# One program behind the setup, and x2 rows that carry the node's inverse root degree

## The diff under test

There is one block behind the setup. The functions that held the blocks now return a program for each engine, and each engine runs its programs one after another; waits stand where a block's end was relied on. The column and row numbers that POOL made at the head of the third block are made in the setup.

The output tensor has 132 columns, of which the host takes 128. Layer 0 uses the same memory as a table of 128 columns. The third pass writes rows of 132: behind x2 four copies of the node's inverse root degree, which DVE copies from `inv_root`; that tile is loaded by one DMA (and a second for the last block) from `dis_tab` in the second pass, runs of 8 values. Row gathers and scatters of layer 1 move 132 columns, and the target's degree is read from the gathered row. The 200 gathers for `dst` are gone. x and x2 have buffers of their own: three and three up to block 24, then six and six, and three x blocks are loaded ahead.

```diff
-    DEG_1 = 96
-    DEG_2 = 256
-    DEEP, WIDER = 12, 24
+    XN, WIDER = 3, 24
-    table = out
+    table = out.rearrange("n w -> (n w)")[0:ROWS * D].rearrange("(n d) -> n d", d=D)
+    beyond = out.rearrange("n w -> (n w)")[ROWS * D:ROWS * W].rearrange("(p f) -> p f", p=P)
...
+                        for lo in range(0, beyond.shape[1], zeros.shape[1]):
+                            n = min(zeros.shape[1], beyond.shape[1] - lo)
+                            sp.dma_start(beyond[:, lo:lo + n], zeros[:, 0:n]).then_inc(emptied, 16)
...
-                        for u in range(RN):
-                            sp.wait_ge(n_out[u], 16 * ((NBIG - u + RN - 1) // RN))
+                    sp.wait_ge(s_pay, PLACED)
+                    sp.wait_ge(g_msg, NG)
...
-            for q in range(lo, hi):
-                n, t = divmod(q, NTILE)
-                ends = (dst_i, src_i)[n]
+            for t in range(lo, hi):
                 pool.indirect_dma_start(
-                    out=flat(norm[n])[:, t:t + 1], out_offset=None, in_=dis_tab[:, :],
-                    in_offset=bass.IndirectOffsetOnAxis(ap=flat(ends)[:, t:t + 1], axis=0)).then_inc(
-                        d_got if q < 2 * NTILE - LATE_TILES else d_late, 16)
+                    out=flat(norm)[:, t:t + 1], out_offset=None, in_=dis_tab[:, :],
+                    in_offset=bass.IndirectOffsetOnAxis(ap=flat(src_i)[:, t:t + 1], axis=0)).then_inc(
+                        d_got if t < NTILE - LATE_TILES else d_late, 16)
...
+            def gpsimd_program(pool):
+                pool.wait_ge(n_landed, NBIG)
                 for g in range(EARLY, NS):
...
-                    gather_degrees(pool, EACH * (NS - FILL - 1), DEG_1)
+                gather_degrees(pool, EACH * (NS - FILL - 1), NTILE - LATE_TILES)
...
+                dve.wait_ge(n_h, 2 * NBIG)
+                dve.wait_ge(s_pay, PLACED)
...
+                sp.wait_ge(p1_tp, NB)
+                for u in range(XN):
                     load_x(sp, u)
+                sp.wait_ge(s_landed, NS)
+                sp.dma_start(inv_root[:, 0:NB - 1, :], dis_tab[0:(NB - 1) * BN, :].rearrange("(k p c) a -> p k (c a)", p=P, c=C)).then_inc(columns, 16)
+                sp.dma_start(inv_root[:, NB - 1, :], dis_tab[TAIL:N, :].rearrange("(p c) a -> p (c a)", c=C)).then_inc(columns, 16)
...
+                act.wait_ge(bn_chain, 6)
                 steps(act, NB, B, relu, 2)
...
+                def load(k):
+                    if k < WIDER + XN:
+                        sp.wait_ge(p3_x2, k - XN + 1)
+                    elif k < WIDER + B:
+                        sp.wait_ge(p3_out[k % B], 16 * (k // B))
+                    else:
+                        sp.wait_ge(p3_x2, k - B + 1)
                     load_x(sp, k)
...
-                    while stored <= k - (LAG if k < WIDER + B else DEEP // 2):
+                    while stored <= k - (XN if k < WIDER + XN else B):
...
-                    gather_degrees(pool, DEG_2, FIRST_LATE)
+                pool.wait_ge(top_row, 6)
...
-                                out=msgs[:, g, j * D:(j + 1) * D], out_offset=None, in_=out[:, :],
+                            out=edge_rows[:, g * J + j, :], out_offset=None, in_=out[:, :],
...
-                                in_=flat(msgs)[:, (g * G2 + j) * D:(g * G2 + j + 1) * D], in_offset=None, compute_op=ALU.add).then_inc(t_sent[g % 2], 16)
+                            in_=edge_rows[:, g * G2 + j, :], in_offset=None, compute_op=ALU.add).then_inc(t_sent[g % 2], 16)
...
+                    dve.wait_ge(p3_xin[k % B], 16 * (k // B + 1))
+                    if XN <= k < WIDER:
+                        dve.wait_ge(p3_out[(k - XN) % B], 16 * ((k - XN) // B + 1))
+                    if k >= WIDER + B:
+                        dve.wait_ge(p3_out[k % B], 16 * (k // B))
+                    dve.tensor_copy(x2_rows(k)[:, :, D:W], inv_root[:, k, :].rearrange("p (c a) -> p c a", a=1).broadcast_to((P, C, W - D)))
+                    dve.tensor_tensor(x2_rows(k)[:, :, 0:D], psum[2 + k % 2][:, :].rearrange("p (c d) -> p c d", c=C),
+                                      x_rows(k).rearrange("p (c d) -> p c d", c=C), ALU.add).then_inc(p3_x2, 1)
...
+                    dve.tensor_tensor(norm[:, k, :], norm[:, k, :], edge_rows[:, k * J:(k + 1) * J, D], ALU.mult).then_inc(m_norm, 1)
+                    dve.wait_ge(m_norm, k + 1)
...
+                act.wait_ge(p2_y, NB)
                 relu1(0, 0)
+                bn_square_root(act, 1)
+                act.wait_ge(bn_chain, 12)
                 steps(act, NB, B, step, 2)
...
+        with nc.Block() as block:
+            @block.sync
+            def _(sp):
+                ln_sp(sp)
+                d1_sp(sp)
+                p2_sp(sp)
+                p3_sp(sp)
```

More of the change, by code:

```diff
@@ L142, in preln_gin_then_gcn @@
         dst_k = sb("dst_k", [P, NG, J])
-        norm = ring("norm", 2, [P, NG, J])
+        norm = sb("norm", [P, NG, J])
         w1 = sb("w1", [D, D])
@@ new lines, in tensor_program, with features @@
+                def tensor_program(pe):
+                    def features(g):
+                        u = g % RN
+                        if not g > GFULL:
+                            pe.wait_ge(g_ea[u], 16 * (g // RN + 1) + (16 if g == GFULL else 0))
+                        wait(pe, g_tc, g - EP + 1)
+                        nc.tensor.transpose(eaT_p[g % EP], flat(ea[u]), ident[:, :]).then_inc(g_tp, 1)
+                        wait(pe, g_er, g - EP + 1)
+                        nc.tensor.matmul(ef_p[g % EP], ones[0:1, :], beB[0:1, :], start=True, stop=False)
+                        pe.wait_ge(g_tc, g + 1)
+                        nc.tensor.matmul(ef_p[g % EP], eaT[g % EP][:, :], WeB[:, :], start=False, stop=True).then_inc(g_ef, 1)
+                    for k in range(NG):
+                        features(k)
+                        if k == 1:
+                            pe.wait_ge(top_max, 1)
+                            nc.tensor.transpose(psum[3][0:EARLY, 0:P], top[:, :], ident[:, :]).then_inc(top_turned, 1)
+                        if k == 2:
+                            pe.wait_ge(top_max, 2)
+                            nc.tensor.transpose(psum[3][0:1, BANK:BANK + EARLY], peak[:, :], ident[0:EARLY, 0:EARLY]).then_inc(top_turned, 1)
+                        g = early_at(k - 2)
+                        if g is not None:
+                            if g == 0:
+                                pe.wait_ge(top_row, 1)
+                            sums(pe, g, same_e, psum[3], 1)
@@ new lines, in sync_program, with load_y, load, store @@
+            def sync_program(sp):
+                def load_y(k):
+                    if not in_sbuf(k % B):
+                        sp.wait_ge(p3_z1, k - B + 1)
+                        load_y1(sp, y1_in, k // B, k % B)
+                def load(k):
+                    if k < WIDER + XN:
+                        sp.wait_ge(p3_x2, k - XN + 1)
+                    elif k < WIDER + B:
+                        sp.wait_ge(p3_out[k % B], 16 * (k // B))
+                    else:
+                        sp.wait_ge(p3_x2, k - B + 1)
+                    load_x(sp, k)
+                def store(k):
+                    sp.wait_ge(p3_x2, k + 1)
+                    lo = SEEN if tail(k) else 0
+                    sp.dma_start(node_rows(out, k, lo), x2_rows(k)[lo:P].rearrange("p c w -> p (c w)")).then_inc(p3_out[k % B], 16)
+                def landed(k):
+                    sp.wait_ge(p3_out[k % B], 16 * (k // B + 1))
+                    sp.sem_inc(p3_landed, 1)
+                def keys(g):
+                    n = E - LASTM * G2 * P if g == LASTM else G2 * P
+                    wait(sp, t_same_, G2 * (g - 1))
+                    sp.dma_start(keyT[g % 2][:, 0:n], src[G2 * P * g:G2 * P * g + n].rearrange(
+                        "(a e) -> a e", a=1).broadcast_to((P, n))).then_inc(s_kin[g % 2], 16)
+                stored, seen_landed, turned_in = 0, 0, B
+                for k in range(XN, NB):
+                    while turned_in <= min(k + (2 if k < WIDER + XN else 0), NB - 1):
+                        load_y(turned_in)
+                        turned_in += 1
+                    load(k)
+                    while stored <= k - (XN if k < WIDER + XN else B):
+                        store(stored)
+                        stored += 1
+                    while seen_landed < stored - 3:
+                        landed(seen_landed)
+                        seen_landed += 1
+                for k in range(stored, NB):
+                    store(k)
+                keys(0)
+                for k in range(seen_landed, NB):
+                    landed(k)
+                for g in range(1, NM):
+                    keys(g)
```

1424 lines of the change are left out of this document (685 added, 739 removed).

## The computation

```python
h = relu(layernorm(x))
msg = h[src] + relu(edge_attr @ We + be)
y = (1 + epsilon) * h + segment_sum(msg, dst)
z = relu(batchnorm(y @ W1 + b1));  z = relu(batchnorm(z @ W2 + b2))
x2 = x + z
h2 = relu(layernorm(x2))
deg = segment_sum(1, src);  dis = where(deg > 0, rsqrt(deg), 0)
out = x2 + segment_sum(dis[src] * dis[dst] * h2[dst], src) @ Wl.T + bl
```

## Baseline

| | us |
|---|---|
| median of 3 runs (2074.31 to 2075.08) | 2074.68 |
| profiled execution | 2081.39 |
| its span | 2079.7 |
| PE, DVE, ACT, POOL busy | 1442.4, 1261.4, 1193.1, 1455.3 |

### Profiler output for the unedited kernel

The page is one execution under the profiler, slowest core; times in us unless marked ns, Lnnn a source line. Parts: engine busy times, 40 slices in busy tenths (PEclk is TensorE's granted clock), DMA queues, the critical chain, the costliest instruction groups (busy, mean ns, idle before and its releaser), DMA issues. The chain is left out here.

```text
span 2079.7 us, 26021 instructions
## 1 busy us (share of the span) xinstructions
PE 1442.4 (69%) x7006; PEld 918.2 (44%) x7006; DVE 1261.4 (61%) x4038; ACT 1193.1 (57%) x1994; POOL 1455.3 (70%) x1224
## 2 busy tenths in 40 slices
PE   4555655549979989970899477877775988885120
PEld 1122332226667555540344144444444888884120
DVE  6899989836685444450677444544447999994000
ACT  4888989959934667660677256655554444442000
POOL 6776765546667566567677777777677788888876
PEclk9976666669989999995999789999996999997555
DMA  7999999833448999990666269999995444443333
GB/s 227 332 330 319 334 305 297 259 77 59 66 92 220 327 333 318 329 302 4 228 206 203 91 233 375 400 405 405 406 406 202 68 69 70 71 71 30 30 31 29
DMA packets 213196, 444.93 MB, mean 214 GB/s; under 512 B 64140, under 2 KB 116502, under 8 KB 206826
## 3 DMA queue, kind: packets, MB, share of 16 engines
q1 hardware_dynamic: 128148, 390.58, 51.5%
q0 software_dynamic: 83200, 52.71, 18.1%
q10 hardware_dynamic: 1728, 0.27, 0.1%
HBM read 279.10 MB, written 164.33 MB: 213 GB/s over the span
## 5 line engine op out<-in xcount | busy, mean ns | idle before, releaser
L186 POOL DMA_INDIRECT out_dram<-big,s_dest_ x200 | 324.2, 1621 | 215.5 <-DMA out_dram<-big,s_dest_ 135.6
L1185 POOL DMA_INDIRECT out_dram<-big,s_dest_ x200 | 331.0, 1655 | 75.3 <-issue 62.2
L1350 PE MATMUL psum<-work,w 128*128 128x512 f32 x392 | 205.1, 649 | 113.6 <-ACT work L1299 113.6
L466 POOL DMA_INDIRECT big<-in_x_dram,src_i x200 | 197.8, 989 | 84.4 <-issue 64.1
L1169 POOL DMA_INDIRECT big<-out_dram,dst_i x200 | 204.9, 1025 | 69.0 <-issue 55.6
L580 ACT ACTIVATE big<-n_x,n_nm,n_rs 128x128 f32<-128x128 f32 x592 | 231.6, 482 | 34.4 <-issue 34.4
L691 POOL DMA_INDIRECT norm<-inv_sqrt_degree,src_i x200 | 200.2, 1001 | 69.3 <-issue 62.4
L691 POOL DMA_INDIRECT norm<-inv_sqrt_degree,dst_i x200 | 191.2, 956 | 73.7 <-issue 60.3
L1195 DVE TENSOR_SCALAR work<-work,cols 128x1024 f32<-128x1024 f32 x98 | 75.4, 770 | 218.4 <-ACT work L1307 218.4
L624 PE MATMUL psum<-WeB,g_eaT 128*128 128x512 f32 x100 | 92.4, 1022 | 153.5 <-ACT g_eaT L587 153.5
L945 PE MATMUL psum<-work,w 128*128 128x512 f32 x392 | 184.4, 593 | 0.2 <-ACT work L983 0.2
(11 more groups left out here) (176 smaller groups left out, 3191.4 us busy)
## 6 DMA issues: line engine op xcount, KB each, us to landing
work<-y_feature_major SPq DMA_DIRECT2D x132, 512.0 KB, 5.7
rows<-out_dram SPq DMA_DIRECT2D x98, 512.0 KB, 6.1
out_dram<-big SPq DMA_DIRECT2D x48, 1024.0 KB, 8.3
n_x<-in_x_dram SPq DMA_DIRECT2D x74, 512.0 KB, 5.9
y_feature_major<-work SPq DMA_DIRECT2D x66, 512.0 KB, 5.0
rows<-in_x_dram SPq DMA_DIRECT2D x62, 512.0 KB, 12.2
out_dram<-rows SPq DMA_DIRECT2D x61, 512.0 KB, 9.2
big<-in_x_dram SPq DMA_DIRECT2D x60, 512.0 KB, 8.3
```

The lines of the kernel that those rows point to most:

```text
L186: pool.indirect_dma_start(out=table[:, :], out_offset=bass.IndirectOffsetOnAxis(ap=dest[:, t:t + 1], axis=0), in_=flat(msgs)[:, t * D:(t + ...
L466: pool.indirect_dma_start(out=msgs[:, g, j * D:(j + 1) * D], out_offset=None, in_=x[:, :], in_offset=bass.IndirectOffsetOnAxis(ap=src_i[:, ...
L1185: pool.indirect_dma_start(out=out[:, :], out_offset=bass.IndirectOffsetOnAxis(ap=dest[:, g * G2 + j:g * G2 + j + 1], axis=0), in_=flat(msg ...
L1350: m = nc.tensor.matmul(psum[u % 2][:, h * BANK:(h + 1) * BANK], w2[:, :], feats[u % 2][:, h * BANK:(h + 1) * BANK], start=True, stop=True)
```

## Timing with the edit

New time over old: 0.967, so faster.

The changed kernel takes **2007.8 us** (median of 4 runs, 2003.6 to 2009.7) where the kernel before takes 2074.9: ratio 0.967, 95% interval 0.964 to 0.969. The forecast was 2020.7, its range 1992 to 2068. The medians differ by 67.1.

The account below looks back on a forecast made before the run. Stages with own limits, two dead stretches held by POOL's gathers, a POOL-bound end. Terms -58 - 33 - 2.5 + 18 + 15 + 3 + 3.5 = -54 us off the median 2074.68 gave 2020.7 us, range 1992 to 2068.

Parts of the forecast that it names:

- One block, -58 and -33: Between passes: without block ends, second pass starts behind first batch norm (-58 us), third pass's second relu behind second (-33 us).
- Degree gathers, 0: 200 of 400 POOL degree gathers go; worth 0, since row gathers had ended before the first payload was there.
- the cover's failure: Before the second layer's scatters: the 0 fails only if gathers end more than some 30 us after the third pass.
- Columns, +18: Second pass: load of 12544 32-byte runs delays y block 6; stall 7 to 22 us, taken +18, ends 0 and +40.
- Rival (a): Columns hide beside the x loads and the third pass does not grow: 1993 us; chance 0.08.
- rival (c): Columns cost what POOL's single-value gathers cost, 9.8 ns each: stall 116 us, 2119 us in all, slower; chance 0.07.
- Third pass, +15: Third pass, priced by bytes: 5.2 MB added at 384 GB/s, +13.5; taken +15 us, ends +8 and +35.
- Three-deep rings: Third pass, first 24 blocks: rings of three and three buffers instead of six shared ones may cost 0 to 10 us.
- my estimate for rows that start off a multiple of 256 B: Third pass, 528 B rows: by the skill's page, +10 us for the gathers and +2 for half of the stores.
- Scatters, +3: Tail: scatter issue unchanged; an extra multiply and wait per weighing, landings perhaps 0.1 us longer; +3 us (0 to +6).
- Setup and layer norm, +1: Start to first scatter behind layer norm: setup +3.5 us (zeroing stores, iotas), saved iotas and barrier -2.5 us.
- The signs named: PE idle at most some 12 us around batch norms; third pass 380-395 us, DMA 0.99; first scatter 38-40 us after DVE's last add.

## Afterwards

### Why the prediction was right or wrong

**One block, -58 and -33: the size right, the cause half.** Both holds went by the microsecond, and it is true that POOL's gathers, not the block, made them: the block's own end costs 0.5 us at the first place and some 4.4 at the second, where the first relu is not put ahead. But that alone is worth 0 at the end of the kernel (ratio 1.000).

**Degree gathers, 0: the step that failed.** I wrote that row gathers had ended before the first payload was there and were not what it waited for. Literally so: they end at 1612.7, the payload at 1616.69. But the scatter starts when the last gather has landed too, and 4.95 us of idle time stands in that very row, while landing took about 5.0 to 5.7 us from the last gather's end where POOL was late. The two paths tied. A path with no slack is worth 0 to shorten, and it also caps what shortening the other is worth. I had set the cover's failure at gathers that end more than 30 us after the third pass; in the earlier trace rows they already ended 34 us after it. With 326 gathers left behind the scatters, the 91 us would have come to 0. The sum came out because the change does both, and that is luck: for one program alone my steps would have given some 90 us, and it gives none.

**Columns, +18: too dear.** The mechanism was there, a stall for y of block 6, of 4 us in the profiled execution. Second passes with the one load took 182.9 to 187.7 us from first relu to square root, those without it or with it split 178.8 to 179.5: 3.4 to 8.9 us. The term was mis-sized by the price of a run: the earlier trace rows has small packets beside large ones and nothing that forces them to be the limit, so 2.25 ns was an upper bound and I took it as the likely value; it measures 0.64. By the Trainium skill ("DMA: Bandwidth & Descriptors", section "Queues, rings and completion order") the y loads would have waited in the ring; the trace shows them not issued at all until 943.34, so this case does not test the rule. Rival (a) had 0 for this, rival (c) 116.

**Third pass, +15: half.** +7.6: bytes rose by 4.1 MB, not 5.2, and the rate from 384 to 387 GB/s. The 3000 packets under 512 B that went do not explain the rate, for the kernel with 512 B rows has 9062 of them and 387 as well; its cause stays open. Of the 7.6, 512 B rows would have saved 5.2. Three-deep rings cost nothing: DVE waited 0.9 us for stores in the whole pass. By the same page of the Trainium skill, section "How a descriptor splits into AXI transactions", my estimate for rows that start off a multiple of 256 B was +12. In this pass 12 us would be a rate of some 375 GB/s; neither 528 nor 516 B rows show it.

**Scatters, +3:** +4.4, but not by my reason. A scatter is no slower (1650 ns, 1655 in the earlier trace rows), and the kernel with 512 B rows and 100 gathers has 469.9 us in this stage, more than the 466.5 here. It was shortest, 454 to 459 us, in the three kernels whose first payload had lain ready for 87 us and more. Which part makes the 4.4 stays open.

**Setup and layer norm, +1:** the first statistics came 4.4 us later, DVE's last instruction of the layer norm only 0.9 later; most of the delay is taken up inside it. **First pass:** -4.8 was not forecast and need not be an effect of the change: the first batch norm ended anywhere from 924 to 938 us in kernels that do nearly the same work up to there.

**The signs named:** PE stood still for 10.8 us at the first batch norm and for 3.0 and 4.1 at the second; the third pass has DMA at 0.98; the first scatter comes 39.2 us behind DVE's last add. All came as written or within a hair of it (the third pass took 379.6 us for 380 to 395, the scatters have a median of 1.56), and none of them could show that POOL's chain was the other half; its idle time ahead of the first row gather would have.

**Two slips in the working.** The ends that I wrote for the terms add up to 1989 and 2070, not to 1997 and 2064; the measured time is inside either. And the earlier trace rows has 88 packets of 4 B among its small ones, so rival (c) is wrong that 32 B is smaller than anything there.

### What to carry to other kernels

Before a wait is costed as a gain, find every engine whose work ends close to the same event, add up its chain from the last place where it stood idle, and write down the slack: two paths that tie make each edit worth nothing alone and both together worth the whole. An engine that is given work in a stage because it "has nothing else to do" there has to be checked for that, above all when the change takes away the dead time in which it worked. A price taken from a mixed row is a bound and goes into the range, not into the sum.

### What the runs showed of the hardware

A load of 12416 runs of 32 B was issued in 0.4 to 1.6 us, and the next DMA on that queue, a small one, held SP for 13.1 to 15.3 us (four profiles). Pieces of 1792 runs were issued in 0.43 to 0.49 us, and the same small load behind the last piece in 0.7 to 0.8 (three profiles). Runs of 32 B passed at 0.64 ns each. Gathers of 128 single values take POOL 1.25 us with the pause in a quiet stretch and 1.33 on average beside the second and third pass. Third passes with x2 rows of 512, 516 and 528 B moved 385 to 387 GB/s.
